# Depthwise stage of a two-layer convolution block: fp32 pooling of the values, operands laid out by column phase, one VectorE step moved

**Profile.** The page is one execution under the profiler, slowest core; times in us unless marked ns, Lnnn a source line. Parts: engine busy times, 40 slices in busy tenths (PEclk is TensorE's granted clock), DMA queues, the critical chain, the costliest instruction groups (busy, mean ns, idle before and its releaser), DMA issues. The chain is left out here.

```text
span 3021.8 us, 95566 instructions
## 1 busy us (share of the span) xinstructions
PE 2640.4 (87%) x36631; PEld 1612.0 (53%) x36631; DVE 2031.7 (67%) x3330; ACT 1582.7 (52%) x2916; POOL 949.7 (31%) x890
## 2 busy tenths in 40 slices
PE   1039999999999999999999999986999984999999
PEld 1016666666666566666666666653444441555555
DVE  5747666666666666666666666658999967556451
ACT  4516555555555555556555555554555544334331
POOL 2014444444444444444444444432223213000000
PEclk9989999999999999999999999998999995999999
DMA  6834444444444444444444444448677645333411
GB/s 235 302 117 100 105 105 105 104 105 104 105 104 104 104 104 105 104 105 105 104 105 104 105 104 104 104 120 185 173 175 183 173 145 156 97 129 84 152 44 45
DMA packets 288437, 371.10 MB, mean 123 GB/s; under 512 B 177888, under 2 KB 254624, under 8 KB 287072
## 3 DMA queue, kind: packets, MB, share of 16 engines
q1 hardware_dynamic: 283152, 362.25, 45.6%
q10 hardware_dynamic: 4560, 2.48, 0.4%
q0 software_dynamic: 384, 1.00, 0.1%
HBM read 140.88 MB, written 100.59 MB: 80 GB/s over the span
## 5 line engine op out<-in xcount | busy, mean ns | idle before, releaser
L933 POOL TENSOR_TENSOR p_lo<-p,p_hi 128x512 f16<-128x512 f32 x576 | 670.3, 1164 | 1058.5 <-ACT p_hi L878 964.7
L877 ACT ACTIVATE p<-ps 128x512 f32<-128x512 f32 x576 | 344.1, 597 | 150.2 <-PE ps L761 124.8
L1002 DVE TENSOR_REDUCE mx<-ps 128x8 f32<-128x512 f32 x582 | 390.5, 684 | 24.6 <-PE ps L730 15.2
L878 ACT ACTIVATE p_hi<-ps 128x512 f16<-128x512 f32 x576 | 340.5, 591 | 0.0
L982 DVE TENSOR_TENSOR v_lo<-ps_p,v_hi 64x192 f16<-64x192 f32 x392 | 146.8, 375 | 260.1 <-ACT v_hi L867 256.3
L673 PE MATMUL ps_l<-slab_hi,wl_hi 128*128 128x384 f16 x882 | 302.3, 343 | 0.0
L674 PE MATMUL ps_l<-slab_lo,wl_hi 128*128 128x384 f16 x882 | 294.0, 333 | 0.0
L675 PE MATMUL ps_l<-slab_hi,wl_lo 128*128 128x384 f16 x882 | 293.7, 333 | 0.0
L1488 PE MATMUL ps_c<-z_hi,w_hi 128*128 128x384 f16 (+1 forms) x864 | 282.8, 327 | 11.6 <-DVE z_lo L1680 11.6
L971 DVE SCALAR_TENSOR_TENSOR k_lo<-ps_p,k_hi 64x384 f16<-64x384 f32 x196 | 107.3, 547 | 274.4 <-ACT k_hi L854 274.3
L993 DVE TENSOR_SCALAR qblk<-q_st,mask 128x768 f16<-128x768 f16 x388 | 288.3, 782 | 0.0
(11 more groups left out here) (182 smaller groups left out, 5865.4 us busy)
## 6 DMA issues: line engine op xcount, KB each, us to landing
qblk<-qblk SPq DMA_DIRECT2D x194, 384.0 KB, 5.2
kz_hi<-k_hi SPq DMA_DIRECT2D x194, 96.0 KB, 2.0
xb<-in_x SPq DMA_DIRECT2D x4, 4608.0 KB, 15.0
local_d<-loc SPq DMA_DIRECT2D x48, 384.0 KB
attn_d<-o_t SPq DMA_DIRECT2D x48, 384.0 KB, 5.0
o_in<-attn_d SPq DMA_DIRECT2D x128, 144.0 KB, 3.7
l_in<-local_d SPq DMA_DIRECT2D x128, 144.0 KB, 3.8
taps<-in_bands SPq DMA_DIRECT2D x32, 576.0 KB, 5.0
```

Of the source, the lines that this page charges most:

```text
L877: act.activation(p32[w % SLOTS][:], ps_2[w % 2][:], ACT.Exp)
L878: act.activation(p_hi[w % SLOTS][:], ps_2[w % 2][:], ACT.Exp).then_inc(s_exp, 1)
L933: pool.tensor_tensor(p_lo[w % SLOTS][:], p32[w % SLOTS][:], p_hi[w % SLOTS][:], ALU.subtract).then_inc(s_plo, 1)
L1002: dve.tensor_reduce(mx[:, w * HALF:(w + 1) * HALF], ps_1[w % 2][:].rearrange("p (h j) -> p h j", h=HALF), AX.X, ALU.max).then_inc(s_max, 1)
```

**Timings so far.**

| what | value |
|---|---|
| time, median of 3 runs | 3022.4 us |
| profiled execution, its own time | 3023.59 us |
| span of that execution | 3021.8 us |
| mean granted TensorE clock, 2100 to 2440 us | 1.00 |
| TensorE busy, 2100 to 2440 us | 312.03 of 340.00 us |
| VectorE busy, 2100 to 2440 us | 319.64 of 340.00 us |
| ScalarE busy, 2100 to 2440 us | 197.76 of 340.00 us |
| GpSimd busy, 2100 to 2440 us | 96.53 of 340.00 us |
| start of r_sum to start of the next chunk's r_sum (2247.73, 2261.03) | 13.30 us |
| a product with the taps, 384 columns, start to start (2249.05, 2249.21, 2249.37, 2249.53) | 0.16 us |

**Reference program.**

```python
out = out.reshape(B, C, Hp, Wp)[:, :, :H, :W]
ax = _avgpool(jnp.pad(out, ((0,0),(0,0),(0,1),(0,0)), mode='reflect'), ws, 1, ws // 2 - 1, 0)
ay = _avgpool(jnp.pad(out, ((0,0),(0,0),(0,0),(0,1)), mode='reflect'), 1, ws, 0, ws // 2 - 1)
out = ax + ay + local
out = jnp.pad(out, ((0, 0), (0, 0), (0, 1), (0, 1)), mode='reflect')
out = _conv(out, w_dw, (ws - 1) // 2, groups=C)      # w_dw: (128, 1, 8, 8), ws = 8
```

**Modification.** vpool becomes fp32 and the values go to it as one fp32 product, without a split. The inputs of r_sum are padded to 104 columns. ScalarE writes the values, and VectorE writes r_sum, in the layout [rows, phase, image, group], so that each product reads 416 consecutive elements. VectorE's o_lo is gone, and its split of the taps moves from before the mixed bands to between r_sum and r_lo. The cleared margins are those of l_in and sum8 in place of r_hi and r_lo.

```diff
-        vpool = tile(top, "vpool", [H, P], F16)
+        vpool = tile(top, "vpool", [H, P], F32)
...
-            l_in = [tile(ctx, f"l_in{i}", [H, CB, W], F32) for i in range(4)]
+            l_in = [tile(ctx, f"l_in{i}", [H, CB, WQ], F32) for i in range(4)]
...
-            sum8 = tile(ctx, "sum8", [H, CB, W], F32)
-            o_hi = tile(ctx, "o_hi", [H, CB, WQ], F16)
-            o_lo = tile(ctx, "o_lo", [H, CB, WQ], F16)
-            r_sum = tile(ctx, "r_sum", [H, CB, W + 1], F32)
-            r_hi = tile(ctx, "r_hi", [H, CB, WQ], F16)
-            r_lo = tile(ctx, "r_lo", [H, CB, WQ], F16)
+            sum8 = tile(ctx, "sum8", [H, CB, WQ], F32)
+            o_ph = tile(ctx, "o_ph", [H, PH, CB, WG], F32)
+            r_sum = tile(ctx, "r_sum", [H, PH, CB, WG], F32)
+            r_hi = tile(ctx, "r_hi", [H, PH, CB, WG], F16)
+            r_lo = tile(ctx, "r_lo", [H, PH, CB, WG], F16)
...
+            def grouped(part):
+                return part[:].rearrange("p k (g f) -> p k g f", f=PH)
+
+            def phases(part):
+                return part[:].rearrange("p f k g -> p k g f")
...
-                        sp.wait_ge(c_olo, n - DEEP + 1)
+                        sp.wait_ge(c_oph, n - DEEP + 1)
...
-                    pool.tensor_tensor(sum8[:], sum4[:, :, 0:W], sum4[:, :, 4:4 + W], ALU.add).then_inc(c_sum8, 1)
+                    pool.tensor_tensor(sum8[:, :, PADL:PADL + W], sum4[:, :, 0:W], sum4[:, :, 4:4 + W], ALU.add).then_inc(c_sum8, 1)
...
-                    pe.wait_ge(c_olo, n + 1)
+                    pe.wait_ge(c_oph, n + 1)
                     pe.wait_ge(c_rlo, n + 1)
-                    terms = ((vpool, o_hi), (vpool, o_lo), (flip, r_hi), (flip, r_lo))
+                    terms = ((vpool, o_ph), (flip, r_hi), (flip, r_lo))
...
-                                out = ps_m[r][ph * Q:(ph + 1) * Q, 0:MN].rearrange("p (k g) -> p k g", g=WG)
-                                src = ap(rows_, CB * WQ, 0, H, ph, [[WQ, CB], [PH, WG]])
-                                mm = pe.matmul(out, place[:, r * Q:(r + 1) * Q], src, start=(k == 0), stop=(k == 3))
+                                mm = pe.matmul(ps_m[r][ph * Q:(ph + 1) * Q, 0:MN], place[:, r * Q:(r + 1) * Q],
+                                               rows_[:, ph].rearrange("p k g -> p (k g)"), start=(k == 0), stop=(k == 2))
...
-                    act.activation(o_hi[:], o_in[j][:], ACT.Copy).then_inc(c_ohi, 1)
+                    act.activation(phases(o_ph), grouped(o_in[j]), ACT.Copy).then_inc(c_oph, 1)
                     act.wait_ge(c_rm, n + 1)
-                    act.activation(r_hi[:, :, PADL:PADL + W + 1], r_sum[:], ACT.Copy).then_inc(c_rhi, 1)
+                    act.activation(r_hi[:], r_sum[:], ACT.Copy).then_inc(c_rhi, 1)
...
-                    dve.scalar_tensor_tensor(out=r_sum[:, :, 0:W], in0=sum8[:], scalar=1.0 / WS, in1=l_in[j][:],
+                    dve.scalar_tensor_tensor(out=phases(r_sum), in0=grouped(sum8), scalar=1.0 / WS, in1=grouped(l_in[j]),
                                              op0=ALU.mult, op1=ALU.add).then_inc(c_r, 1)
...
-                    dve.wait_ge(c_ohi, n + 1)
-                    dve.tensor_tensor(o_lo[:], o_in[j][:], o_hi[:], ALU.subtract).then_inc(c_olo, 1)
                     dve.wait_ge(c_rhi, n + 1)
-                    dve.tensor_tensor(r_lo[:, :, PADL:PADL + W + 1], r_sum[:], r_hi[:, :, PADL:PADL + W + 1],
-                                      ALU.subtract).then_inc(c_rlo, 1)
+                    dve.tensor_tensor(r_lo[:], r_sum[:], r_hi[:], ALU.subtract).then_inc(c_rlo, 1)
...
                     if late := chunk(t, j, 1):
-                        split_taps(*late)
                         mixed_lo(*late)
                     if late := chunk(t, j, 2):
                         rest(*late)
+                    if late := chunk(t, j, 1):
+                        split_taps(*late)
+                    if late := chunk(t, j, 2):
                         split_in(*late)
```

More of the change, by code:

```diff
@@ L1098, in build @@
             c_edge = sem("edges_zeroed")
-            EDGES = 2 * (4 + 2)
+            EDGES = 2 * (8 + 1)
             c_mir = sem("mirrored_column_written")
-            c_ohi = sem("values_hi_split")
-            c_olo = sem("values_lo_split")
+            c_oph = sem("value_phases_written")
             c_sum2 = sem("row_pairs_summed")
@@ L1146, in load_rows @@
                     if past(n - DEEP + 1):
-                        sp.wait_ge(c_olo, n - DEEP + 1)
+                        sp.wait_ge(c_oph, n - DEEP + 1)
                         sp.wait_ge(c_r, n - DEEP + 1)
-                    for src, dst in ((attn_d, o_in[j][:, :, PADL:PADL + W]), (local_d, l_in[j][:])):
+                    for src, dst in ((attn_d, o_in[j][:, :, PADL:PADL + W]), (local_d, l_in[j][:, :, PADL:PADL + W])):
                         for b in range(B):
@@ L1172, in step @@
                         store(*done)
-                sp.wait_ge(c_edge, 8)
+                sp.wait_ge(c_edge, 16)
                 steps(sp, step)
@@ L1183, in _ @@
             def _(pool):
-                for part in (*o_in, r_hi, r_lo):
+                for part in (*o_in, *l_in, sum8):
                     pool.memset(part[:, :, 0:PADL], 0.0).then_inc(c_edge, 1)
@@ L1311, in rest @@
                     dve.wait_ge(c_sum8, n + 1)
-                    dve.scalar_tensor_tensor(out=r_sum[:, :, 0:W], in0=sum8[:], scalar=1.0 / WS, in1=l_in[j][:],
+                    dve.scalar_tensor_tensor(out=phases(r_sum), in0=grouped(sum8), scalar=1.0 / WS, in1=grouped(l_in[j]),
                                              op0=ALU.mult, op1=ALU.add).then_inc(c_r, 1)
                     dve.wait_ge(c_r, n + 1)
-                    dve.tensor_copy(r_sum[:, :, W:W + 1], r_sum[:, :, W - 2:W - 1]).then_inc(c_rm, 1)
+                    edge, inner = divmod(PADL + W, PH), divmod(PADL + W - 2, PH)
+                    dve.tensor_copy(r_sum[:, edge[1], :, edge[0]], r_sum[:, inner[1], :, inner[0]]).then_inc(c_rm, 1)
                 def split_in(t, j, n):
-                    dve.wait_ge(c_ohi, n + 1)
-                    dve.tensor_tensor(o_lo[:], o_in[j][:], o_hi[:], ALU.subtract).then_inc(c_olo, 1)
                     dve.wait_ge(c_rhi, n + 1)
-                    dve.tensor_tensor(r_lo[:, :, PADL:PADL + W + 1], r_sum[:], r_hi[:, :, PADL:PADL + W + 1],
-                                      ALU.subtract).then_inc(c_rlo, 1)
+                    dve.tensor_tensor(r_lo[:], r_sum[:], r_hi[:], ALU.subtract).then_inc(c_rlo, 1)
                 def split_taps(t, j, n):
@@ L1737, in constants @@
     pooled = ((d >= -PADL) & (d <= WS - 1 - PADL)).astype(np.float64) + ((h == H - 2) & (H - row <= WS - 1 - PADL))
-    c["vpool_d"] = (pooled * inside / WS).astype(np.float16)
+    c["vpool_d"] = (pooled * inside / WS).astype(np.float32)
     c["flip_d"] = ((d == 0) & inside).astype(np.float16)
```

**After the run.** The edit cost 1.3% of the run time.

The changed kernel takes 3059.7 us (median of 4 runs, 3055.8 to 3061.5) against 3021.6 us before: ratio 1.0126, 95% interval 1.0109 to 1.0144. It is slower by 38 us, where 3003 was predicted. The profiled execution took 3055.81 us, its span is 3054.0 us.

What follows compares the result with a forecast made beforehand. VectorE's cycle was taken to bound the depthwise stage. Per turn, -0.1 + 0.25 - 1.0 = -0.85 us, held to -0.65 for waits, times 31 chunks gave -20 us: 3003 us, range 2994 to 3040.

Steps and rivals of the forecast that it cites:

- VectorE's cycle sets the stage: Depthwise stage: VectorE is 94% busy, and a chunk's 13.30 us are one turn of its list.
- Taking o_lo, the values' low part, away: VectorE's list: o_lo (1.88 us) goes, taps_lo (1.35) runs beside r_hi; r_lo starts 1.7 us after the copy, against 1.8: -0.1.
- GpSimd's sum of eights falls to 2.8 us: GpSimd's sum8: 3.84 us beside taps_lo becomes 2.8 to 2.9 us beside the band differences: -1.0 us a turn.
- A row block of mixing takes 1.1 us: TensorE: with operands read in order, fp16 group 0.19 us, fp32 product 0.72, row block 1.1 against 1.48.
- The rival: TensorE: 0.37 us is four streams' price, not the stride's; fp32 group 1.48 us, time 3070 us; slower had chance 0.24.
- The longer r_sum and r_lo cost +0.13 and +0.12: VectorE's turn: longer r_sum adds 0.13 us and longer r_lo 0.12.
- the forecast of -0.85 us a turn: Depthwise turn: -0.1 + 0.25 - 1.0 = -0.85 us, held to -0.65 for waits.
- Times 31 chunks: Depthwise stage: -0.65 us a turn times 31 chunks gives -20 us.
- The prediction's condition: Depthwise turn: it falls to about 12.6 us if the last m_lo is done 6.9 us in; expected near 6.3 us.
- the 12.6 forecast: Depthwise stage: a turn of VectorE's list falls from 13.30 to about 12.6 us.

**Why the prediction was wrong.**

The prediction was 3003 us, 20 less than before; the changed kernel took 38 more. The main cause: r_sum, VectorE's combination of GpSimd's sum and the local part, writes its result with 1664 bytes from one element to the next. That takes 3.08 us where the same 1664 elements in memory order take 1.88, on a cycle that sets the stage. With that write alone put in memory order (the values then stand in the wrong columns, so only the time counts) the kernel took 3001.3 us, 58 us less than the changed one. Of these, 37 us are 1.2 us in 31 turns; most of the rest is the second cause, TensorE's clock, which rose from 0.89 to 0.95 as the turns got shorter.

A turn is one chunk's pass through VectorE's list, from one mirror copy to the next. The steps of the prediction, one by one:

- **VectorE's cycle sets the stage: right at full clock.** The 1.2 us of r_sum's write came back whole in the turn: 13.65 us with it, 12.46 without. At the lower clock TensorE's mixing joins the cycle (below).
- **Taking o_lo, the values' low part, away and putting the split of the taps (its low part taps_lo, 1.35 us) in its place, beside ScalarE's r_hi, gives 0.1 us: nearly right.** r_lo starts 1.84 us after the copy that follows r_sum, against 1.89 before, and waits 0.40 us for r_hi. Of the 1.88 us removed nearly nothing was the cycle's gain, since r_hi took its place.
- **GpSimd's sum of eights falls to 2.8 us: right.** It fell from 3.84 to 2.79 us. With the taps' split put back beside it (in the kernel with r_sum in order and TensorE kept busy) it took 3.82 us, the turn went from 12.55 to 13.52, and the time from 2996.3 to 3025.9 us. The Trainium skill, "GPSIMD Engine Reference", 1. Specifications, says that GpSimd shares its SBUF interfaces with VectorE and contends with VectorE instructions that have two SBUF inputs. The trace agrees: the split has two such inputs and held the sum up, the band differences (m_lo) have one and read PSUM for the other, and beside them the sum takes 2.79 us, against 2.78 with VectorE idle. The two operations differ in more than that, in size and type, and no run here takes these apart.
- **A row block of mixing takes 1.1 us, the fp32 group 0.72 and the fp16 groups 0.19: right at full clock.** They took 1.07, 0.71 and 0.18. The rival, that 0.37 us is the price of four streams at once, fell: with the columns of a phase side by side in memory the same four streams take half.
- **"The longer r_sum and r_lo cost +0.13 and +0.12": this step failed.** r_lo did (1.76 to 1.89 us). r_sum grew by 1.33 us, 0.13 for its elements and 1.2 for its write. The prediction costed it by its elements alone, though the change says where each lands. With the write in it, the forecast of -0.85 us a turn should have been -0.85 + 1.2 = +0.35 at full clock; the trace has 13.65 against 13.31. ScalarE's copy of the values doubled in the same way, 3.14 us against 1.58, without harm: it runs beside GpSimd's sum and r_sum and is done before r_hi is due. The Trainium skill, "SBUF — State Buffer", Door 1: The DMA port swizzle, says that consecutive accesses in one 16-byte line of SBUF run at full bandwidth and each access that crosses to a new line pays a penalty. The trace agrees for elements of 4 bytes: one in each line, written or read, cost 3.08 to 3.26 us for 1664 elements on both engines, in order 1.59 on ScalarE and 1.88 on VectorE. For TensorE's fp16 operands, four products at once, full bandwidth within a line was not seen: with two elements read of each line, 416 columns took 0.37 us, in order 0.18.
- **"Times 31 chunks" took the clock for granted: the second failure.** Mixing at full clock leaves TensorE 10.55 us of work in a turn of 13.65, before it was 12.29 in 13.31. It idles about 2.0 to 3.1 us before each mixing, against 1.0 to 1.2 before, and the granted clock of 2100 to 2440 us fell from 1.00 to 0.89. At 1.2 GHz a row block takes 2.08 us. The prediction's condition, the last band difference done 6.9 us into the turn, held at full clock (5.9 us) and failed in the slowest turn (9.2 us, behind GpSimd's sum); three of four turns last 14.3 to 15.9 us. With nine products of each chunk done twice, only to keep TensorE busy, the clock was 0.99 and the time 3039.1 us: 21 us less for more work. With both causes taken away it was 2996.3 us, in turns of 12.55 against the 12.6 forecast. The prediction checked only how long TensorE's mixing takes at full clock, not what the idle rest does to its clock.
- **The range** ended at 3040 us, and the one way to a slower kernel that was named, at a chance of 0.24, was TensorE's four streams at once. Neither the write nor the clock was in it, so that chance was not given for what happened.

**What to carry to other kernels.**

A layout that serves one engine is paid by the one that makes it: cost every access pattern on both sides, and look for an engine with slack for the rearranging step. ScalarE had it here for the values and VectorE hadn't for r_sum; a kernel with r_sum rearranged by another engine was not tried. An engine that is made faster inside a fixed cycle idles, and for TensorE the idle time can cost its clock: here the granted clock of 0.89 rose to 0.95 with a shorter cycle and to 0.99 with extra work for TensorE. An operation with two SBUF inputs, such as the taps' split here, is best kept away from a GpSimd operation that the cycle waits for: it cost 1.0 us a turn.

**What the runs showed of the hardware.**

- Separating four phases of 1664 fp32 elements costs about as much by writing far apart (VectorE 3.08, ScalarE 3.14 us) as by reading every fourth (3.23 and 3.26 us).
- Four fp16 products on four groups of 32 columns, each streaming 416 elements: 0.37 us with 8 bytes from element to element, 0.18 us in order.
- Useless TensorE work made the program faster: nine more products a chunk, granted clock 0.89 to 0.99, 21 us less.
- The granted clock changed in a pattern locked to the turns: 13.65, 15.85, 14.29 and 14.29 us at 1.00, 0.78, 0.88 and 0.88, over and over. Why it is this pattern stays open.
